# Graph layer on one core: the layer-2 sums by target one step later, with four buffers, and the edge rows loaded by ScalarE

### What does this kernel compute?

```python
# x: [10000, 512] float32; src, dst: [2500] int32, edges sorted by dst
def gat_conv(x, src, dst, W, att_src, att_dst, bias, heads, out_ch):
    h = (x @ W).reshape(N, heads, out_ch)                     # layer 2: 8 heads x 64
    e = leaky_relu(a_src[src] + a_dst[dst], 0.2)
    ...                                                       # softmax of e by target: alpha
    msg = h[src] * alpha[:, :, None]
    out = segment_sum(msg, dst)
    return out.reshape(N, heads * out_ch) + bias              # src, dst hold 2500 edges and a self-loop per node

def mix(x):                                                   # linear attention over all 10000 rows
    q = softmax(proj(Wq, bq)); k = softmax(proj(Wk, bk)); v = proj(Wv, bv)
    context = einsum('bhtd,bhte->bhde', k, v)
    ...

x = x + log_softmax(gat_conv(relu(gat_conv(layernorm(x), ...)), ...)) + mix(layernorm(x))
x = x + switch_ffn(layernorm(x))
```

### Which lines change?

The messages `m2`, the two 0/1 matrices `same2` and `goes2`, the copied sums `z32`, the scatter indices `scat2` and the edge rows `edge_y` get four buffers each in place of two (`m2s` keeps two), and `edge_y_load` and `z_store` four semaphores each. `sum_by_target`, `rows_of_z` and `scatter_z` run one step later. `load_edges` moves from SyncE's stream to ScalarE's, where it is issued behind the exponentials of the step three steps ahead of the message.

```diff
-        edge_y = place("edge_y", [ROWS, 2, 2, D])
-        m2 = place("m2", [ROWS, 2, D])
+        edge_y = place("edge_y", [ROWS, 4, 2, D])
+        m2 = place("m2", [ROWS, 4, D])
         m2s = place("m2s", [ROWS, 2, D])
-        same2 = place("same2", [ROWS, 2, ROWS])
-        goes2 = place("goes2", [ROWS, 2, ROWS])
-        z32 = place("z32", [ROWS, 2, D])
-        scat2 = place("scat2", [ROWS, 2], I32)
+        same2 = place("same2", [ROWS, 4, ROWS])
+        goes2 = place("goes2", [ROWS, 4, ROWS])
+        z32 = place("z32", [ROWS, 4, D])
+        scat2 = place("scat2", [ROWS, 4], I32)
...
# SyncE
-            def load_edges(t):
-                j = t % 2
-                if t < 2:
-                    sp.wait_ge(al_out[1], 1)
-                    sp.wait_ge(g2_stash[0], 16 * (ET // 2))
-                    sp.wait_ge(g2_stash[1], 16 * (ET // 2))
-                else:
-                    sp.wait_ge(m2_set, t - 1)
-                sp.dma_start(edge_y[:, j, :, :].rearrange("p r d -> p (r d)"),
-                             edge_y_table[t * ROWS:(t + 1) * ROWS, :]).then_inc(edge_y_load[j], 16)
...
-                    if isinstance(i, int) and i >= LOGIT_PAIRS:
-                        for t in range(ET):
-                            if (SUM_AT - 1 + t - (t < 2)) // SUBS == m:
-                                load_edges(t)
...
# GpSimd: own_message, scatter_z
-                pool.wait_ge(edge_y_load[j], 16 * (t // 2 + 1))
+                pool.wait_ge(edge_y_load[k], 16 * (t // 4 + 1))
...
-                if t >= 2:
-                    pool.wait_ge(z_store[j], 16 * (t // 2))
+                if t >= 4:
+                    pool.wait_ge(z_store[j], 16 * (t // 4))
...
-                        if 0 <= t - 2 < ET:
-                            scatter_z(t - 2)
+                        if 0 <= t - 3 < ET:
+                            scatter_z(t - 3)
...
# ScalarE
+            def load_edges(t):
+                j = t % 4
+                if t < 4:
+                    for stash in g2_stash:
+                        act.wait_ge(stash, 16 * (ET // 2))
+                else:
+                    act.wait_ge(m2_set, t - 3)
+                act.dma_start(edge_y[:, j, :, :].rearrange("p r d -> p (r d)"),
+                              edge_y_table[t * ROWS:(t + 1) * ROWS, :]).then_inc(edge_y_load[j], 16)
+
             def rows_of_z(t):
-                j = t % 2
+                j = t % 4
                 act.wait_ge(z_bank, t + 1)
-                if t >= 2:
-                    act.wait_ge(z_store[j], 16 * (t // 2))
+                if t >= 4:
+                    act.wait_ge(z_store[j], 16 * (t // 4))
                 nc.scalar.activation(z32[:, j, :], banks[3][0:ROWS, :], ACT.Copy).then_inc(z_out, 1)
...
-                    if late and 0 <= g - SUM_AT - 2 < ET:
-                        rows_of_z(g - SUM_AT - 2)
+                    if late and 0 <= g - SUM_AT - 3 < ET:
+                        rows_of_z(g - SUM_AT - 3)
                     exponentials(i, u)
+                    if late and 0 <= g - SUM_AT + 3 < ET:
+                        load_edges(g - SUM_AT + 3)
...
# VectorE: message2
-                dve.wait_ge(edge_y_load[j], 16 * (t // 2 + 1))
-                if t >= 2:
-                    dve.wait_ge(z_bank, t - 1)
+                dve.wait_ge(edge_y_load[t % 4], 16 * (t // 4 + 1))
+                if t >= 4:
+                    dve.wait_ge(z_bank, t - 3)
...
# TensorE
-                    if late and 0 <= g - SUM_AT - 1 < ET:
-                        sum_by_target(g - SUM_AT - 1)
+                    if late and 0 <= g - SUM_AT - 2 < ET:
+                        sum_by_target(g - SUM_AT - 2)
```

More of the change, by code:

```diff
@@ L456, in gps_layer @@
         g2_load = [sem(f"g2_load{j}") for j in range(2)]
-        z_store = [sem(f"z_store{j}") for j in range(2)]
+        z_store = [sem(f"z_store{j}") for j in range(4)]
         tok_store = [sem(f"tok_store{j}") for j in range(2)]
@@ L537, in gps_layer @@
         lt_out = sem("lt_out")
-        edge_y_load = [sem(f"edge_y_load{j}") for j in range(2)]
+        edge_y_load = [sem(f"edge_y_load{j}") for j in range(4)]
         m2s_set = sem("m2s_set")
@@ L651, in gps_layer @@
         SOFT_AT, SUM_AT = LOGIT_PAIRS * STEPS, LOGIT_PAIRS * STEPS + 17
-        assert SUM_AT + ET + 2 <= PAIRS * STEPS
+        assert SUM_AT + ET + 3 <= PAIRS * STEPS
         SORT_AT, GATHER_AT = 1, SUBS + 3
@@ L1075, in own_message @@
             def own_message(t):
-                j = t % 2
-                pool.wait_ge(edge_y_load[j], 16 * (t // 2 + 1))
+                j, k = t % 2, t % 4
+                pool.wait_ge(edge_y_load[k], 16 * (t // 4 + 1))
                 if t >= 2:
                     pool.wait_ge(m2_set, t - 1)
-                nc.gpsimd.tensor_tensor(groups(m2s[:, j, :], HEADS), groups(edge_y[:, j, 1, :], HEADS),
+                nc.gpsimd.tensor_tensor(groups(m2s[:, j, :], HEADS), groups(edge_y[:, k, 1, :], HEADS),
                                         spread(alpha_s[:, t, :], HD), ALU.mult).then_inc(m2s_set, 1)
             def scatter_z(t):
-                j = t % 2
+                j = t % 4
                 pool.wait_ge(z_out, t + 1)
-                if t >= 2:
-                    pool.wait_ge(z_store[j], 16 * (t // 2))
+                if t >= 4:
+                    pool.wait_ge(z_store[j], 16 * (t // 4))
                 nc.gpsimd.tensor_copy(scat2[:, j:j + 1], scat_i[:, t:t + 1]).then_inc(z_staged, 1)
@@ L1129, in _ @@
                 serve_pair(i)
-            for j in range(2):
-                pool.wait_ge(z_store[j], 16 * (ET // 2))
+            for j in range(4):
+                pool.wait_ge(z_store[j], 16 * (ET // 4))
             phase_end(pool, 3)
@@ L1771, in message2 @@
                     dve.wait_ge(al_out[1], 1)
-                dve.wait_ge(edge_y_load[j], 16 * (t // 2 + 1))
-                if t >= 2:
-                    dve.wait_ge(z_bank, t - 1)
-                nc.vector.tensor_tensor(groups(m2[:, j, :], HEADS), groups(edge_y[:, j, 0, :], HEADS),
+                dve.wait_ge(edge_y_load[t % 4], 16 * (t // 4 + 1))
+                if t >= 4:
+                    dve.wait_ge(z_bank, t - 3)
+                nc.vector.tensor_tensor(groups(m2[:, t % 4, :], HEADS), groups(edge_y[:, t % 4, 0, :], HEADS),
                                         spread(alpha_e[:, t, :], CLS), ALU.mult).then_inc(m2_times, 1)
                 tgt = dst_bc[0:ROWS, t * ROWS + 1:(t + 1) * ROWS + 1]
-                nc.vector.tensor_scalar(same2[:, j, :], tgt, dst_f[:, t:t + 1], None, ALU.is_equal)
-                nc.vector.tensor_scalar(goes2[:, j, :], tgt, dst_bc[0:ROWS, t * ROWS:t * ROWS + 1], last_row[:, :],
+                nc.vector.tensor_scalar(same2[:, t % 4, :], tgt, dst_f[:, t:t + 1], None, ALU.is_equal)
+                nc.vector.tensor_scalar(goes2[:, t % 4, :], tgt, dst_bc[0:ROWS, t * ROWS:t * ROWS + 1], last_row[:, :],
                                         ALU.is_equal, ALU.mult).then_inc(mask2_set, 1)
@@ L1785, in add_own @@
                 dve.wait_ge(m2s_set, t + 1)
-                nc.vector.tensor_tensor(m2[:, j, :], m2[:, j, :], m2s[:, j, :], ALU.add).then_inc(m2_set, 1)
+                nc.vector.tensor_tensor(m2[:, t % 4, :], m2[:, t % 4, :], m2s[:, j, :], ALU.add).then_inc(m2_set, 1)
             def keys_queries(i, u):
@@ L2226, in sum_by_target @@
                     pe.wait_ge(z_out, t)
-                    nc.tensor.matmul(z, goes2[:, j, :], z32[:, 1 - j, :], start=True, stop=False)
-                nc.tensor.matmul(z, same2[:, j, :], m2[:, j, :], start=t == 0, stop=True).then_inc(z_bank, 1)
+                    nc.tensor.matmul(z, goes2[:, t % 4, :], z32[:, (t - 1) % 4, :], start=True, stop=False)
+                nc.tensor.matmul(z, same2[:, t % 4, :], m2[:, t % 4, :], start=t == 0, stop=True).then_inc(z_bank, 1)
             def serve_pair(i):
```

### What does the profiler show before the change?

One profiled execution on the slowest core, in us unless ns is written; L12 is line 12 of the kernel. 1 busy time (PEld: TensorE's weight loads), 2 busy tenths in 40 slices (PEclk: granted clock), 3 DMA queues, 4 the chain that ended last, 5 costly groups with the idle time before them and its releaser, 6 DMA issues.

```text
span 3386.9 us, 48840 instructions
## 1 busy us (share of the span) xinstructions
PE 3102.3 (92%) x15371; PEld 2517.2 (74%) x15371; DVE 2002.2 (59%) x3908; ACT 1245.5 (37%) x2949; POOL 1765.2 (52%) x1484
## 2 busy tenths in 40 slices
PE   5999999999998999859999996776999899969998
PEld 4777788888876888647777774555878787858887
DVE  6644244344363333337777864545899899956765
ACT  3333343343330111135555543332333343434443
POOL 3655333333242444438887854443665666645554
PEclk9999999999998999979999998886998998879999
DMA  5554555455433121066666454434466665446553
GB/s 157 142 142 87 166 200 181 165 199 182 152 129 123 63 79 68 11 167 211 220 203 192 125 153 133 130 95 128 131 167 148 163 152 153 147 127 195 174 181 109
DMA packets 200348, 495.49 MB, mean 146 GB/s; under 512 B 57262, under 2 KB 57358, under 8 KB 189964
## 3 DMA queue, kind: packets, MB, share of 16 engines
q1 hardware_dynamic: 107732, 329.97, 31.7%
q10 hardware_dynamic: 46408, 94.41, 9.4%
q0 software_dynamic: 46080, 69.67, 7.3%
HBM read 275.23 MB, written 230.40 MB: 149 GB/s over the span
## 4 chain that ended last, share of the span: by engine, by line
PE 60%; issue 14%; POOL 10%; DVE 9%; DMA 5%; ACT 1%; POOLq 0%; DVEq 0%; SPq 0%; ACTq 0%
PE bank L437 18%; PE bank L439 18%; PE bank L438 17%; POOL kbuf L1097 2%; DMA att_bc<-in_L_gnn_att_dst 1%; DMA xn<-in_x 1%; PE bank L2387 1%; POOL h1l L953 1%; POOL kl L1106 1%; POOL k_total L1101 1%; PE bank L2379 1%; PE bank L2081 1%; POOL token_of_slot L1162 1%; DVE newt L1951 1%; PE bank L2343 1%
## 5 line engine op out<-in xcount | busy, mean ns | idle before, releaser
L953 POOL TENSOR_TENSOR h1l<-relu,h1h 128x500 fp32r<-128x500 f32 x160 | 268.0, 1682 | 324.7 <-ACT h1h L1251 309.2
L1364 ACT ACTIVATE kbuf<-kbuf,kq_max 125x64 f32<-125x64 f32 x640 | 161.7, 335 | 289.9 <-DVE kq_max L1800 289.7
L437 PE MATMUL bank<-W2h,h1h 128*125 128x512 f32 x640 | 259.4, 405 | 8.5 <-POOL h1l L953 8.3
L437 PE MATMUL bank<-xTh,W1h 128*128 128x500 f32 x640 | 252.5, 395 | 6.2 <-ACT h1h L1251 4.8
L439 PE MATMUL bank<-W2h,h1l 128*125 128x512 f32 x640 | 254.3, 397 | 0.0
L438 PE MATMUL bank<-W2l,h1h 128*125 128x512 f32 x640 | 254.2, 397 | 0.0
L439 PE MATMUL bank<-xTh,W1l 128*128 128x500 f32 x640 | 252.7, 395 | 0.0
L438 PE MATMUL bank<-xTl,W1h 128*128 128x500 f32 x640 | 249.5, 390 | 0.0
L1097 POOL TENSOR_TENSOR kbuf<-kbuf,kq_rec 125x512 f32<-125x512 f32 x80 | 132.2, 1652 | 164.7 <-DVE kq_rec L1807 164.3
L1249 ACT ACTIVATE relu<-bank,b_col 128x500 f32<-128x500 f32 x160 | 108.5, 678 | 268.8 <-PE bank L439 237.1
L1532 DVE TENSOR_TENSOR xTl<-bank,xTh 128x500 fp32r<-128x500 f32 x80 | 50.7, 674 | 225.8 <-ACT xTh L1216 225.7
(11 more groups left out here) (373 smaller groups left out, 9459.5 us busy)
## 6 DMA issues: line engine op xcount, KB each, us to landing
xt_hi_table<-xTh SPq DMA_DIRECT2D x20, 1000.0 KB
xt_lo_table<-xTl SPq DMA_DIRECT2D x20, 1000.0 KB
y_table<-y2o ACTq DMA_DIRECT2D x80, 250.0 KB
kTh<-xt_hi_table SPq DMA_DIRECT2D x20, 1000.0 KB, 7.0
kTl<-xt_lo_table SPq DMA_DIRECT2D x20, 1000.0 KB, 10.2
q_table<-qbuf ACTq DMA_DIRECT2D x80, 250.0 KB
x_table<-x1row ACTq DMA_DIRECT2D x20, 903.0 KB
xn<-in_x SPq DMA_DIRECT2D x20, 896.0 KB
```

The lines of the kernel that those rows point to most:

```text
L437: nc.tensor.matmul(out_, ah, bh, start=first and n == 0, stop=False)
L953: nc.gpsimd.tensor_tensor(h1l[:, f, :], relu[:, f % 2, :], h1h[:, f, :].bitcast(F32), ALU.subtract).then_inc(h_lo, 1)
L1364: ins = nc.scalar.activation(buf[:, k, h * HD:(h + 1) * HD], buf[:, k, h * HD:(h + 1) * HD], ACT.Exp, bias=kq_max[:, b, n, h:h + 1])
```

### What were the times without the change?

| | |
|---|---|
| median of 3 runs | 3397.26 us (3396.63 to 3399.69) |
| the profiled execution | 3388.64 us, span 3386.9 us |
| PE busy | 3102.3 us, 92% of the span |
| DVE busy | 2002.2 us, 59% |
| ACT busy | 1245.5 us, 37% |
| POOL busy | 1765.2 us, 52% |
| DMA | 495.49 MB, mean 146 GB/s |
| PE busy from 1660 to 1960 us | 297.22 of 300 us |
| PE busy from 1960 to 2290 us | 257.93 of 330 us |

### What happened to the run time?

Run time went down by 1.6%.

| | before | after |
|---|---|---|
| median | 3396.95 us (3391.29 to 3399.69, 4 runs) | 3344.19 us (3340.2 to 3347.92, 4 runs) |
| ratio, 95% interval | | 0.9844 (0.983 to 0.9858) |
| profiled execution | 3388.64 us, span 3386.9 us | 3347.92 us, span 3346.2 us |
| first to last message of layer 2 | 287.2 us | 232.6 us |
| VectorE's waits for edge rows | 59.6 us | 0 |

The kernel became 1.56% faster, 52.8 us by the medians. The spans of the two profiled executions differ by 40.7 us only: that of before is faster than all of its four runs and that of after is the slowest of its four. In the latter the first message starts 10.6 us later (1996.4 against 1985.7 us), and behind the last message it takes 3.2 us more. Of the 10.6 us, 6.7 us are there at the first message of layer 1 (1059.1 against 1052.4 us), in a stage that the change leaves alone.

The account below looks back on a forecast made before the run. The prediction took the loop of VectorE, ScalarE and GpSimd as the bound, not TensorE. Its message stretch falls from 287.2 to 232.9 us, so 54 us go: 3343 us, 8 times in 10 between 3333 and 3363.

Parts of the forecast that it names:

- The loop of the ordinary step: In layer 2's message steps, waits run through VectorE, ScalarE and GpSimd, not TensorE: 12.26 us a step, left unchanged.
- The holes close: In layer 2's messages, VectorE's five waits for edge rows, 59.6 us in total, go with loads three steps ahead.
- The sum: Layer 2's first to last message, 287.2 us, becomes nineteen steps of 12.26 us, 232.9 us, so 54 us go.
- Why the rows were late: SyncE issues kx rows first and edge rows right behind, at 2097.75 us; the message starts only at 2111.10 us.
- ScalarE's waits for z's store: ScalarE gets z late through z's store: 45.2 us of waits, nearly all off the loop, about 4 us of longer steps.
- The other side: Earlier edge loads compete with next macro tile's 4 MB; TensorE projects late, five 13 us stalls return: 3400 us, slower 0.02.
- The last scatter comes a step later: At the end of layer 2's messages, one more step before the last scatter hides behind the stage's tail.

### Why was the prediction right?

3343 us were forecast and 3344.19 measured. The parts of it:

**The loop of the ordinary step is VectorE, ScalarE and GpSimd, and the change leaves it.** Right. It took 12.26 us before and takes 12.26 us after, and VectorE's wait for GpSimd's self product is 69.3 us in both. The rows of the chain name GpSimd alone; that the other two belong to the loop is read from the waits: in a step ScalarE waits up to 7.1 us for VectorE's maxima, VectorE 0.8 us for ScalarE's exponentials and 3.5 us for GpSimd's product. TensorE waits up to 2.4 us a step for VectorE after the change, so it still isn't the bound, with little to spare.

**The holes close.** Right, and this is the main cause. Before, VectorE waited five times, 59.6 us in total, for the edge rows of a message, while the others ran dry (from 2098.8 to 2113.0 us ScalarE and GpSimd show no work and TensorE 5.47 us). After, no such wait is left, and first and last message stand 232.6 us apart in place of 287.2: 54.6 us less, where 54 were forecast from nineteen ordinary steps. With only the edge loads changed (ScalarE issues them three steps ahead, sums as before) the kernel took 3339.02 us beside 3390.11 us of before, ratio 0.9856, within the noise of the whole change's 0.9844.

The sum was not made from the 59.6 us, and that was well: a hole is partly paid back. Behind the hole that ends at 2111.10 us the next message comes after 10.35 us, not 12.26. VectorE's message times of the kernel before show it:

```profile
2083.96 0.65 DVE L1775 TENSOR_TENSOR m<-edge_y,alpha_e 125x512 f32<-125x512 f32 x1
...
2121.45 0.65 DVE L1775 TENSOR_TENSOR m<-edge_y,alpha_e 125x512 f32<-125x512 f32 x1
```

From the message ahead of the hole to the one behind it, 37.49 us pass where two ordinary steps are 24.52: a wait of 14.82 us cost 13.0.

**Why the rows were late.** The prediction had SyncE's order, kx rows first and edge rows right behind, and didn't say how much of the wait is the late issue and how much the 2 MB under way. Each of the five waits before is the load's time from issue to use less its lead, the time from issue to when VectorE wanted the rows (start of the message less its wait):

| issued, us | wanted | used | lead | issue to use | wait |
|---|---|---|---|---|---|
| 1988.14 | 1998.10 | 2000.75 | 10.0 | 12.6 | 2.65 |
| 2031.25 | 2035.69 | 2047.76 | 4.4 | 16.5 | 12.07 |
| 2097.75 | 2096.28 | 2111.10 | -1.5 | 13.4 | 14.82 |
| 2161.65 | 2160.12 | 2174.51 | -1.5 | 12.9 | 14.39 |
| 2224.40 | 2222.37 | 2238.08 | -2.0 | 13.7 | 15.71 |

Three times SyncE, held in its wait for `kx_done`, issued the rows only after VectorE wanted them. More lead is what closes the holes, whoever gives it. With SyncE issuing the loads ahead of that wait, four buffers deep, there were no holes and the ratio was 0.9847, the same as from ScalarE's queue (0.9844). With ScalarE issuing them only one step ahead, 8.5 us of holes were left and the ratio was 0.9847 too. So neither ScalarE's queue nor the three steps are needed for the gain, but an issue about a step ahead that waits for no other chain of work is. Being first in the queue doesn't do it: with the first edge load of a macro tile put right ahead of the kx rows, but behind the wait for `kx_done`, the load still took 12.5 us at the third of these places, and holes of 40.6 us in total stayed.

The 2 MB have their part all the same, by moving at the same time and not by their place. With neither kx rows nor turned tiles being loaded, a load was there within 7.1 us (in the run with one step of lead). With that in place of the 12.6 to 16.5 us, and the same issues, the five waits would add up to about 29 us in place of 59.6 (an estimate). No run here issues the rows late without the 2 MB, so this share isn't shown.

The Trainium skill, page "DMA: Bandwidth & Descriptors", section "Issuing engines are not separate DMA queues", says that DMAs started by ScalarE, SyncE or GpSimd run on the same 16 engines and interleave, whoever started them. The trace agrees: with the edge rows in ScalarE's queue, one step ahead, 0.35 MB of that queue and 0.95 MB of SyncE's moved together from 2058.5 to 2064.8 us, and the 500 KB took 13.1 us from issue to use.

**ScalarE's waits for z's store.** This step missed. The prediction put down 45.2 us of them as nearly all off the loop, worth some 4 us of longer steps. That holds for the loop: three steps of 13.6, 14.1 and 12.9 us make 3.8 us more than 12.26 us each. But it overlooked that they lengthen the holes: z comes late, so TensorE sums late, sets `kx_done` late, and SyncE issues the edge rows late. With only the four buffers for the sums, which ended these waits, the kernel took 3377.15 us beside 3393.28 (ratio 0.9956) and the holes were 49.9 us in place of 59.6. With the later step as well and the edge loads as before, it took 3369.5 beside 3390.11 (ratio 0.995), and the holes were 37.4 us. Since early loads close the holes altogether, this gain isn't added to theirs: the parts are worth 51 and 20.6 us alone and 52.8 us together. The forecast of the whole was untouched by the miss; one for the sums' part alone, made in the same way, was 18.5 us off (3388 us at least, measured 3369.5).

**The other side: the earlier loads crowd the next macro tile, and the stalls return.** It didn't happen. TensorE's waits after are at most 2.4 us and for VectorE, not for a DMA, and the DMA's share is 0.50 in 1960 to 2250 us (before 0.42 in 1960 to 2290).

**The last scatter comes a step later, hidden by the tail.** Right: from the last message to VectorE's copy of the kx sums it is 35.9 us before (2272.9 to 2308.8) and after (2229.0 to 2264.9). The last scatter is issued at 2261.3 us, and SyncE's first load from the table that it writes at 2285.6, 24 us behind it (before at 2298.2 and 2329.7).

### What carries over to other kernels?

A small load that an inner loop wants at once should not stand behind a wait of another chain in the issuing engine's stream: compare its lead, from the issue to the time at which the consumer wanted the data (start less idle), with the time that such a load takes beside the traffic of that moment. If the lead is shorter, move the issue ahead of the wait and give it the buffers for that, whoever issues it; a better place in the queue behind the same wait wins little. When two changes close the same hole from two sides, their gains alone don't add up, so price them together by the step that the loop can do without the hole. Waits that lie off the loop can still set when a hole begins, through an engine that releases the loads.

### What was not expected of the hardware?

A 500 KB load issued ahead of 2 MB of kx rows in the same queue was used only 12.5 us later, at 193 GB/s in that stretch. Being first let it begin 3.4 us after its issue, where behind the 2 MB it began after 7.2 us; but its 4 KB packets then moved beside the 8 KB packets of the later loads and took 8.2 us in place of 4.7. Even by itself the load used only 31.7% of the 16 engines' time, 126 GB/s, where the kx rows ran at 232 GB/s. Why it spreads no wider, the runs don't show.
